# Both layer-norm normalisations of a fused attention and feed-forward layer, moved from VectorE to GpSimd

**Trace summary.** The page is one execution under the profiler, slowest core; times in us unless marked ns, Lnnn a source line. Parts: engine busy times, 40 slices in busy tenths (PEclk is TensorE's granted clock), DMA queues, the critical chain, the costliest instruction groups (busy, mean ns, idle before and its releaser), DMA issues.

```text
span 1980.5 us, 34962 instructions
## 1 busy us (share of the span) xinstructions
PE 1808.5 (91%) x10870; PEld 1041.2 (53%) x10870; DVE 1623.9 (82%) x5566; ACT 1112.3 (56%) x2150; POOL 629.2 (32%) x890
## 2 busy tenths in 40 slices
PE   5789999999999999999999999999999999999887
PEld 3555555554555555555555555565555555544433
DVE  5668988888888888888888888888888888878783
ACT  3326655556665566665555666555666555655544
POOL 6442333233333233233323333322323332311010
PEclk8789999999999999999999999999999999999998
DMA  6673223333233323422333332332333232232201
GB/s 188 191 163 97 78 88 99 104 94 96 91 92 100 113 68 97 123 88 86 98 96 90 112 92 76 103 109 78 102 97 105 84 100 83 65 87 70 59 12 49
DMA packets 220469, 189.44 MB, mean 96 GB/s; under 512 B 63387, under 2 KB 195371, under 8 KB 220284
## 3 DMA queue, kind: packets, MB, share of 16 engines
q1 hardware_dynamic: 219840, 186.83, 32.5%
q10 hardware_dynamic: 444, 0.38, 0.1%
HBM read 118.64 MB, written 69.27 MB: 95 GB/s over the span
## 4 chain that ended last, share of the span: by engine, by line
PE 52%; DVE 31%; ACT 7%; issue 6%; DMA 2%; SPq 1%; ACTq 0%; DVEq 0%; POOL 0%; POOLq 0%
PE rows L1196 10%; PE o_bank L1175 9%; PE scores L1259 9%; PE scores L1158 7%; DVE rows L1365 6%; DVE scores L1343 5%; DVE maxima L1370 5%; PE bank L1270 5%; PE bank L1288 3%; ACT probs L1037 3%; PE bank L1220 3%; PE scores L1261 2%; DVE maxima L1365 2%; PE bank L1214 2%; DVE scores L1345 1%
## 5 line engine op out<-in xcount | busy, mean ns | idle before, releaser
L1037 ACT ACTIVATE probs<-scores 128x512 f32<-128x512 f32 (+1 forms) x1280 | 672.0, 555 | 518.3 <-DVE scores L1343 302.9
L1370 DVE TENSOR_REDUCE maxima<-rows 128x1 f32<-128x512 f32 (+4 forms) x896 | 479.8, 552 | 167.2 <-PE rows L1196 163.5
L1158 PE MATMUL scores<-stack_q,stack_k 99*128 99x512 bf16 (+3 forms) x1536 | 431.8, 332 | 78.0 <-ACT probs L1037 70.0
L1196 PE MATMUL rows<-stack_k,stack_q 96*128 96x256 bf16 (+3 forms) x2048 | 460.9, 291 | 15.8 <-DVE maxima L1365 7.1
L1365 DVE CUSTOM_DVE_ANT_0 rows<-rows,near_rows 128x256 f32<-128x256 f32 (+1 forms) x1024 | 394.2, 431 | 48.0 <-PE rows L1196 47.4
L1196 PEld LDWEIGHTS rows<-stack_k,stack_q 96*128 96x128 bf16 x2048 | 175.2, 98 | 316.1 <-issue 114.4
L1343 DVE TENSOR_TENSOR scores<-scores,near_cols 128x256 f32<-128x256 f32 x768 | 321.1, 431 | 17.0 <-PE scores L1158 16.8
L1175 PE MATMUL o_bank<-probs,v_aug 128*32 128x512 f32 (+3 forms) x3072 | 317.1, 500 | 2.8 <-ACT probs L1037 2.8
L1259 PE MATMUL scores<-again,w_cols 128*128 128x256 f32 x1024 | 274.7, 391 | 3.1 <-DMA b_cols<-in_b_cols_dram 3.1
L1270 PE MATMUL bank<-w_proj,act_t 128*128 128x256 f32 x1024 | 255.4, 382 | 22.7 <-DVE y L1400 22.3
L1158 PEld LDWEIGHTS scores<-stack_q,stack_k 99*128 99x128 bf16 x1536 | 140.3, 98 | 250.1 <-ACT probs L1037 194.6
(11 more groups left out here) (123 smaller groups left out, 2107.3 us busy)
## 6 DMA issues: line engine op xcount, KB each, us to landing
parts_d<-part SPq DMA_DIRECT2D x96, 256.0 KB, 2.2
stack_q<-parts_d SPq DMA_DIRECT2D x378, 64.0 KB, 3.0
stack_k<-parts_d SPq DMA_DIRECT2D x378, 64.0 KB, 2.3
kept_d<-kept SPq DMA_DIRECT2D x31, 512.0 KB, 2.9
again<-kept_d SPq DMA_DIRECT2D x31, 512.0 KB, 3.3
x<-in_x_dram SPq DMA_DIRECT2D x32, 256.0 KB, 3.4
turns<-turns_d SPq DMA_DIRECT2D x32, 256.0 KB, 2.9
v_d<-v SPq DMA_DIRECT2D x32, 256.0 KB, 2.4
```

The costliest lines, as they stand in the source:

```text
L1037: act.activation(probs[:, (g * NS + s) % PROBS, h, 0:width], ring[(rings + ring_n[1]) % RING][:, 0:width], ACT.Exp, scale=float(D) ** -0.5 ...
L1158: ins = pe.matmul(ring[(rings + ring_n[1]) % RING][:, c0:c0 + w], stack_k[g % 2][:, h, kb * P:(kb + 1) * P], stack_q[g % 2][:, h, q0:q0 + ...
L1196: ins = pe.matmul(tile[:, c0:c0 + k1 - k0], stack_q[ag % 2][0:STACK, h, qb * P:(qb + 1) * P], stack_k[ag % 2][0:STACK, h, k0:k1], start=Tr ...
L1370: ins = dve.tensor_reduce(maxima[:, part, m:m + n], tile[:, c0:c0 + n * w].rearrange("p (n w) -> p n w", w=w), AX.X, ALU.max)
```

**Timings so far.**

| what | value |
|---|---|
| time, median of 3 runs | 1983.5 us (1981.84 to 1984.29) |
| the profiled execution's own time | 1982.37 us |
| its span in the profile | 1980.5 us |
| mean granted TensorE clock | 0.978 |
| TensorE busy | 1808.5 us (91%) |
| VectorE busy | 1623.9 us (82%) |
| ScalarE busy | 1112.3 us (56%) |
| GpSimd busy | 629.2 us (32%) |
| chain that ended last | PE 52%, DVE 31%, ACT 7%, issue 6%, DMA 2% |

**Reference program.**

```python
xn = (x - mean(x)) / sqrt(var(x) + 1e-5)                 # first normalisation ("center")
# attention on xn
q, k, v = heads(xn @ Wq + bq), heads(xn @ Wk + bk), heads(xn @ Wv + bv)
q, k = rotary(q), rotary(k)
att = softmax(causal((q @ k.T + rel_bias) / sqrt(16)))
attn = merge(att @ v) @ Wp + bp
# feed-forward on xn: one of 16 columns is kept for each token
logits = cosine(xn, col_emb) + sigmoid(gelu(xn @ gate_w1 + gate_b1) @ gate_w2 + gate_b2)
weights = one_hot(argmax(logits)) * softmax(logits)
y = (gelu(xn @ W_cols + b_cols) * weights) @ proj_w + proj_b + xn
ffn = (y - mean(y)) * rsqrt(var(y) + 1e-5) * ln_g + ln_b  # second normalisation ("finish")
out = x + attn + ffn
```

**Patch.**

`center` and `finish` are issued by GpSimd with the same operands and operations. In the closing list, `center` stands directly behind `stats`; it was last. The semaphore waits that order reuse of `moments`, `moments2`, `y2` and `rstd` are adapted, and the two stages leave the table of VectorE's costs, which places row tiles only ahead of the `shift` stage.

```diff
@@ -164,8 +164,8 @@
            "next turn 1", "next v 1", "next hidden", "mask_turn", "next gate"]
 CLOSING = [("load", None), ("load_v", None), ("neurons", (0, 0)), ("neurons", (0, 1)), ("pv", NS - 1), ("o_out", 1),
            ("neurons", (1, 0)), ("neurons", (1, 1)), ("neurons", (2, 0)), ("shift", None),
-           ("stats", None), ("choose", None), ("neurons", (2, 1)), ("neurons", (3, 0)), ("finish", None),
-           ("neurons", (3, 1)), ("tie", None), ("o_turn", 1), ("shift_turn", None), ("center", None)]
+           ("stats", None), ("center", None), ("choose", None), ("neurons", (2, 1)), ("neurons", (3, 0)), ("finish", None),
+           ("neurons", (3, 1)), ("tie", None), ("o_turn", 1), ("shift_turn", None)]
 FRONT = {"x_turn", "qk_begun", "qk", "v", "hidden", "gate", "choose", "tie", "cast", "left", "middle"}
 FRONT_AHEAD = {"stats", "center"}
 FRONT_BEHIND = {"choice", "mask_turn"}
@@ -177,8 +177,8 @@
 PE_TIME = {"score": 2, "pv": 9, "columns": 9, "neurons": 10, "x_turn": 4, "qk": 9, "v": 9, "qk_begun": 9,
            "project_begun": 9, "hidden": 9, "mask_turn": 2, "o_turn": 4, "y_turn": 4,
            "project": 9}
-DVE_TIME = {"score": 2, "center": 7, "qk": 7, "v": 5, "gate": 1, "choose": 3, "tie": 4, "choice": 3,
-            "y2_stats": 10, "mask_turn": 3, "left": 6, "o_turn": 6, "project": 6, "finish": 7, "stats": 10}
+DVE_TIME = {"score": 2, "qk": 7, "v": 5, "gate": 1, "choose": 3, "tie": 4, "choice": 3,
+            "y2_stats": 10, "mask_turn": 3, "left": 6, "o_turn": 6, "project": 6, "stats": 10}
 
 
 def with_rows(plan, first, last, rows):
@@ -883,9 +883,23 @@
                         pool.wait_ge(norm_step, n * NORM_STEPS + 1)
                         pool.tensor_tensor(rstd[:, :], norm[:, 0, :], power[:, :], ALU.pow) \
                             .then_inc(rstd_ready, 1)
+                    elif stage == "center":
+
+                        pool.wait_ge(rstd_ready, n + 1)
+                        wait(pool, kept_out, (n - 1) * 16)
+                        for t in range(CT):
+                            ins = pool.tensor_scalar(normed(g)[0][:, t, :], x[:, c % 2, t, :], moments[:, t, 0:1],
+                                                     rstd[:, t:t + 1], ALU.subtract, ALU.mult)
+                        ins.then_inc(xn_ready, 1)
                     elif stage == "finish":
 
                         mb, mc, m = ffn_of(b, g, 1)
+                        pool.wait_ge(rstd2_ready, m + 1)
+                        wait(pool, rest_all, m)
+                        for t in range(CT):
+                            ins = pool.tensor_scalar(y2n[:, t, :], y2[:, t, :], moments2[:, t, 0:1],
+                                                     rstd2[:, t:t + 1], ALU.subtract, ALU.mult)
+                        ins.then_inc(y2n_ready, 1)
                         pool.wait_ge(y2n_ready, m + 1)
                         for t in range(CT):
                             ins = pool.tensor_tensor(y2n[:, t, :], y2n[:, t, :], gain[:, :], ALU.mult)
@@ -1402,6 +1416,7 @@
                                           .to_broadcast((P, 4, GH, D)), ALU.mult).then_inc(bank_drained[i], 1)
                     elif stage == "stats":
                         dve.wait_ge(x_in[c % 2], (fb * (NC // 2) + (c // 2 + 1)) * 16)
+                        wait(dve, moments_ready, n)
                         for t in range(CT):
                             ins = dve.bn_stats(stats[:, t, :], x[:, c % 2, t, :])
                         ins.then_inc(stats_done, 1)
@@ -1409,16 +1424,11 @@
                         alone(dve)
                         wait(dve, norm_step, n * NORM_STEPS - 2)
                         alone(dve)
+                        wait(dve, xn_ready, n)
+                        alone(dve)
                         for t in range(CT):
                             ins = dve.bn_aggr(moments[:, t, :], stats[:, t, :])
                         ins.then_inc(moments_ready, 1)
-                    elif stage == "center":
-                        dve.wait_ge(rstd_ready, n + 1)
-                        wait(dve, kept_out, (n - 1) * 16)
-                        for t in range(CT):
-                            ins = dve.tensor_scalar(normed(g)[0][:, t, :], x[:, c % 2, t, :], moments[:, t, 0:1],
-                                                    rstd[:, t:t + 1], ALU.subtract, ALU.mult)
-                        ins.then_inc(xn_ready, 1)
                     elif stage == "qk":
                         dve.wait_ge(bank_filled[i], use + 1)
                         if g == -LEAD:
@@ -1501,6 +1511,7 @@
                         mb, mc, m = ffn_of(b, g, 1)
                         dve.wait_ge(weight_ready, m + 1)
                         dve.wait_ge(skip_ready, m + 1)
+                        wait(dve, y2n_ready, m)
                         for t in range(CT):
                             ins = dve.scalar_tensor_tensor(out=y2[:, t, :], in0=bank[:, t * C:(t + 1) * C],
                                                            scalar=weight[:, mc, t:t + 1], in1=skip[:, t, :],
@@ -1509,6 +1520,7 @@
                     elif stage == "y2_stats":
                         i, use = bank_use(bank_n, needs)
                         dve.wait_ge(bank_drained[i], use + 2)
+                        wait(dve, moments2_ready, ffn_of(b, g, 1)[2])
                         for t in range(CT):
                             ins = dve.bn_stats(stats2[:, t, :], y2[:, t, :])
                         ins.then_inc(stats2_done, 1)
@@ -1517,15 +1529,6 @@
                         for t in range(CT):
                             ins = dve.bn_aggr(moments2[:, t, :], stats2[:, t, :])
                         ins.then_inc(moments2_ready, 1)
-                    elif stage == "finish":
-
-                        mb, mc, m = ffn_of(b, g, 1)
-                        dve.wait_ge(rstd2_ready, m + 1)
-                        wait(dve, rest_all, m)
-                        for t in range(CT):
-                            ins = dve.tensor_scalar(y2n[:, t, :], y2[:, t, :], moments2[:, t, 0:1],
-                                                    rstd2[:, t:t + 1], ALU.subtract, ALU.mult)
-                        ins.then_inc(y2n_ready, 1)
                     elif stage == "project":
                         dve.wait_ge(bank_filled[i], use + 1)
                         dve.wait_ge(rest_in_done[arg % 2], projected(b, g) * (NC // 2 * 16) + (arg // 2 + 1) * 16)
```

**Effect.** The kernel needs nearly the same time, 0.26% less.

The changed kernel took 1978.57 us (median, 1975.05 to 1985.34), the kernel before 1984.2 us (1977.9 to 1987.36) in the same comparison. The ratio is 0.9974, with a 95% interval of 0.9965 to 0.9984: faster by about 0.26%, some 5 us. The forecast was 1961 us, 23 us less.

What follows compares the result with a forecast made beforehand. The prediction took TensorE (busy 91%) and its waits for VectorE at head-group boundaries to set the time. 1983.5 us minus 20 (multiply earlier) minus 3 (centring), GpSimd's additions costing nothing, gave about 1961 us, range 1944 to 1981.

Steps and rivals of the forecast that it cites:

- the 20 us expected from the multiply: At head-group boundaries: the multiply freeing TensorE's bank comes earlier, shortening TensorE's wait by 0.65 us times 31, about 20 us.
- the assumed 31: The boundary between two head groups was taken to come about 31 times, each with the same saving.
- The further 3 us expected from the first normalisation: Centring behind the multiply moves off VectorE; counted as 0 to 0.5 us a boundary, 3 us in the sum.
- the multiply comes about 0.7 us earlier: In VectorE's boundary queue: the second normalisation, 0.73 us ahead of the multiply, goes, so the multiply comes about 0.7 us earlier.
- the transposes were long done: At the boundary read: the transposes that the multiply reads were done at 1017.81, so the multiply can come earlier.
- TensorE's wait shrinks by almost as much: TensorE's wait for the multiply, 22.3 us in all, shrinks by 0.65 us at each of 31 boundaries, about 20 us.
- the centring, behind the multiply: VectorE's centring, 2.26 us at the boundary read, hardly holds up TensorE: removing it gives 0 to 0.5 us a boundary.
- GpSimd's added instructions cost nothing: Four more GpSimd instructions a boundary, 731 ns each: widening of v ends 2.9 us later, at 1024.7; TensorE needs it at 1029.75.
- the slower case: GpSimd's subtract-multiply takes 2.5 us each, the probability-value product starts 2 us late 31 times: about 2025 us; chance of slower 0.12.

**Why the prediction was wrong in size: three limits stood in a row.**

At a boundary between two head groups VectorE starts with the shift reduction and later does the multiply that frees a bank; TensorE waits for that bank, does the column matmuls, and then the first score matmul. The prediction was 1961 us, 23 us less than before. The direction and the place were right: the kernel is faster, and the gain comes where TensorE waits for the multiply. The size was wrong: the gain is about 5 us. The measured 1978.57 us lies within the range of 1944 to 1981 us because that range reached almost to the time before; it does not bear the forecast out.

The main cause is that close behind the 0.73 us taken out of VectorE's queue stood two other limits: the transposes that the multiply reads, and the transfers of the shifts that the first score matmul reads. At 12 of the 26 boundaries they left 0.08 us of the 0.65 us expected. Of the 20 us expected from the multiply that takes 6.8 us; the other 14 boundaries gained 0.41 us each, but for one, which takes 3.4 us more, and the five of the assumed 31 at which nothing moved take 3.3 us. The further 3 us expected from the first normalisation did not come at all.

With the third shift transfer issued from another queue and VectorE's three tie instructions moved behind the multiply, the ratio to the kernel before went to 0.9945 (0.9928 to 0.9961) from the change's 0.9974 (0.9965 to 0.9984); the ties moved alone left it at 0.9971 (0.9960 to 0.9982). So the limit of the transfer is shown by a run. That of the transposes is read from the traces: the multiply never came earlier than 0.33 us behind their end, whatever was taken from VectorE's queue.

- That the multiply comes about 0.7 us earlier: this step failed. It came 0.41 us earlier at 13 boundaries, 0.06 us at one and 0.22 us at 12. Of the 0.73 us only 0.53 us came free, because the next instruction starts before the normalisation's end and because the normalisation had filled the wait of the instruction behind it, `tied`, for the row maximum `top`. One wait and one semaphore increment, which the change put between statistics and aggregation, cost 0.11 us. They are a part of the diff that the forecast did not price. With the second normalisation alone moved, and these gone, the multiply came 0.52 us earlier. Even with VectorE's queue empty it came 0.60 us earlier, since the reciprocal stands between the transposes and the multiply.
- That the transposes were long done, at 1017.81 us: true of the boundary that was read, where it is 3.06 us behind the shift reduction. At 12 of the 26 boundaries they end at 3.45 us, and there the multiply could not come before 3.77. One boundary was read for two kinds.
- That TensorE's wait shrinks by almost as much, 0.65 us times 31, about 20 us: this failed most. The wait shrank by 8.1 us in all, from 22.3 to 14.2 us, and with VectorE's queue empty 11.1 us of it remained, so 20 us was never to be had there. At the 12 boundaries the first score matmul came 0.08 us earlier, although the multiply came 0.22 us earlier, since it then waited for the shift transfers. The number of boundaries was 26. At four further ones, where VectorE has no statistics to do, the transposes were the limit already before the change, and the multiply stayed where it was although the second normalisation was moved there too. From the first to the 28th shift reduction the trace is 6.1 us shorter, and the boundaries add up to 6.4 us.
- That the centring, behind the multiply, gives 0 to 0.5 us a boundary, a few us in all: the lower end was right and the 3 us in the sum were not. With the first normalisation alone on GpSimd the kernel was slower than before, ratio 1.0018 (1.0005 to 1.0030). VectorE's freed time became idle time: its biases wait 67.6 us for TensorE's scores, before it was 17.0 us.
- That GpSimd's added instructions cost nothing, at 731 ns each: each took 1.22 us. The widening of v, which follows them, ended 12.2 us behind the shift reduction instead of 7.1 us, but the product that needs it had started 15.0 us behind it in the kernel before. So it still cost nothing, and the slower case with GpSimd at 2.5 us each did not come.
- The start-up, which the prediction left out: TensorE's first transposes wait 5.4 us for GpSimd's centring, 3.5 us for VectorE's. With the start-up's centring back on VectorE the ratio was 0.9979 (0.9965 to 0.9992), so whether this reaches the end is open.

Part of the difference between single traces is in the landing of the shift transfers: at some boundaries the first score matmul came late, by up to 0.5 us in the trace before and 0.6 us in the trace after.

**What to carry to other kernels.**

Taking an instruction off a queue is worth at most the distance to the next limit of the consumer. So look, in each kind of the repeated stage, at when every other input of the waiting instruction was ready, and then at the same for the instruction after it. Price the waits that a move adds: here one wait and one increment cost 0.11 us where a small instruction takes 0.18 us, and an instruction that fills a semaphore wait is worth less than its duration. If a change moves two things, time each alone: with the second normalisation alone moved the ratio was 0.9962 (0.9949 to 0.9975), with the first alone 1.0018 (1.0005 to 1.0030), so one gave all the gain and the other a small loss.

**What the runs showed of the hardware.**

GpSimd's subtract-multiply with two per-partition operands took 1.22 us for 128x256 in float32, its two-input multiply 0.73 us, VectorE's subtract-multiply in the second normalisation 0.41 us. In the start-up, where GpSimd was silent, two centring instructions took 0.73 us on VectorE; beside GpSimd's gain multiply and residual addition they took 2.26 us. The Trainium skill, in "SBUF — State Buffer", section "Who interferes with whom", says that such an instruction of VectorE can take the port pair that it shares with GpSimd, and that the second to issue then waits until the first is done. The longer time agrees with that rule; which mode the instruction ran in, and which of the two waited, is not shown here.

The three small shift transfers take 1.79 us to issue in one queue, and with one of them in ScalarE's queue both queues began within 0.01 us of each other. The Trainium skill, in "Trainium Kernel Development and Optimization", section "Key Constraints", says that issuing from several engines saves only the issuing sequencer's time. The trace agrees: the last of the three landed 6.32 instead of 6.95 us behind the shift reduction, 0.63 us or one issue earlier, with 1.8 us from its issue to its landing both times. The first score matmul came 0.15 us earlier.
